# Ends of two attention layers interleaved with the fronts of their experts

### What is the reference?

```python
ctx = jnp.einsum('gqk,gkd->gqd', attn, v)
ctx = ctx.reshape(nh, b, sq, hn)
ctx = jnp.transpose(ctx, (2, 1, 0, 3)).reshape(sq * b, h)
out = ctx @ Wproj.T + bproj
...
logits = jnp.einsum('th,eh->te', x, router_w)        # layer 1's experts
act = jax.nn.silu(gate) * up                         # per expert
out = jnp.einsum('eth,te->th', out_e, combine)       # combine: router weights
```

### What was edited?

It touches only the order and the sources of the work at five places; no arithmetic of the blocks changes. (a) `SoftmaxAttention` gets two subclasses with their own engine functions. In layer 0's (`CausalAttention`), F0's `gate_pe(0, 0)`, `up_pe(0, 0)` and `logits_pe(0)` stand between the last sums, spreads and output; VectorE makes half 0's gate and remainder ahead of the reciprocal. The second spread of the last batch uses bank 6 instead of 7. (b) In layer 1's (`OpenAttention`), `out_pe` takes the list of source batches and writes blocks 0 and 1 to banks 0 to 3, so that batches 0 to 2 can be added before batch 3 is there; the last exponential goes ahead of `inv_act`; F1's splits of chunks 0 and 1 go to the end of batch 2; and half 0 of F1 is gated between the tails. (c) In F1 and F3 chunk 2's `gate_pe` for both halves stands ahead of chunk 0's `down_pe`; `silu_act` waits for the product before. (d) F3's router weights of expert 0 (chunks 0 and 1) are spread by two matmuls with a row of ones (`first_weights_pe`) and copied by ScalarE (`first_weights_act`), not loaded. (e) The output goes in three DMAs. The constants get one more memset, for that row of ones.

```diff
 # layer 0, TensorE's end (A0)
                 self.sums_pe(pe, B - 1)
+                F0.gate_pe(pe, 0, 0)
                 self.spread_pe(pe, B - 1, 0)
+                F0.up_pe(pe, 0, 0)
                 self.spread_pe(pe, B - 1, 1)
+                F0.logits_pe(pe, 0)
                 self.out_pe(pe, B - 1)
 # layer 0, VectorE's end
                 F0.gate_h_dve(dve, 0)
+                F0.low_h_dve(dve, 0)
                 self.inv_dve(dve, B - 1)
                 self.norm_dve(dve, B - 1, 0)
                 self.norm_dve(dve, B - 1, 1)
-                    F0.low_h_dve(dve, 0)
...
 # layer 1, TensorE's end (A1)
                 self.scores_t_pe(pe, B - 1, 3)
+                self.out_pe(pe, 0, range(B - 1))
                 self.mix_pe(pe, B - 1, 2)
                 self.mix_pe(pe, B - 1, 3)
                 self.sums_pe(pe, B - 1)
+                self.out_pe(pe, 1, range(B - 1))
                 self.spread_pe(pe, B - 1, 0)
                 self.spread_pe(pe, B - 1, 1)
-                    for tb in range(B):
-                        self.out_pe(pe, tb, bank[tb], lambda b: work[:, b, tb * T:tb * T + T])
+                self.out_pe(pe, 0, (B - 1,))
+                self.out_pe(pe, 1, (B - 1,))
+                self.out_pe(pe, 2, range(B))
+                self.out_pe(pe, 3, range(B))
+            def out_at(self, tb, m):
+                return bank[2 * tb + m][:, 0:T] if tb < 2 else bank[2 * tb + 1][:, m * T:m * T + T]
+            def out_pe(self, pe, tb, sources):
+                if sources[0] == 0 and tb == 0:
+                    pe.wait_ge(n_maxed, 8 * (self.first + B))
+                if sources[-1] == B - 1:
+                    pe.wait_ge(n_normed, 2 * (self.first + B) - 1 + tb // 2)
+                else:
+                    pe.wait_ge(n_normed, 2 * (self.first + B) - 2)
...
 # layer 1, ScalarE, end of the loop over b
                     self.ctx_act(act, b, 0)
...
+                    if b + 1 == B:
+                        self.exp_act(act, b, 3)
                     self.inv_act(act, b, 1)
+                    if b == B - 2:
+                        for p in (0, 1):
+                            F1.split_gu_act(act, p)
+                            F1.split_d_act(act, p)
-                self.exp_act(act, B - 1, 3)
                 self.ctx_act(act, B - 1, 1)
+                F1.tanh_act(act, 0)
 # layer 1, VectorE's end (GpSimd's gu_pool and d_pool of chunks 0, 1 move to b == B - 2 likewise)
                 self.norm_dve(dve, B - 1, 1)
-                    for tb in range(B):
-                        self.tail_dve(dve, tb, bank[tb])
+                self.tail_dve(dve, 0)
+                self.tail_dve(dve, 1)
+                F1.gate_h_dve(dve, 0)
+                self.tail_dve(dve, 2)
+                F1.low_h_dve(dve, 0)
+                self.tail_dve(dve, 3)
 # experts, TensorE (F1 and F3)
                     L.gate_up_pe(pe, 1, 1)
                     if L.name == "L3":
                         L.turn_pe(pe)
+                    L.gate_pe(pe, 2, 0)
+                    if L.name == "L3":
+                        L.first_weights_pe(pe)
+                    L.gate_pe(pe, 2, 1)
                     L.down_pe(pe, 0, 0)
+                    if L.name == "L3":
+                        pe.wait_ge(first_copied, 2)
                     L.down_pe(pe, 0, 1)
+            def first_weights_pe(self, pe):
+                pe.wait_ge(self.c_copied, 2 * self.k + 2)
+                for half in range(2):
+                    pe.matmul(bank[FIRST_BANKS[half]][:, :], one_row[0:1, :], c_t[0:1, half * HALF:half * HALF + HALF],
+                              start=True, stop=True).then_inc(first_mm, 1)
...
             def silu_act(self, act, p, half):
                 act.wait_ge(self.gate_mm, self.count(p, half))
+                if p:
+                    act.wait_ge(self.mul, self.count(p - 1, half))
...
 # the output, SyncE
-            sp.wait_ge(F3.x_done, 12)
-            sp.dma_start(out, x[:, :, :]).then_inc(out_done, 16)
+            sp.wait_ge(F3.x_done, 10)
+            sp.dma_start(out[:, :, 0:HALF], x[:, :, 0:HALF]).then_inc(out_done, 16)
+            for m in range(KC):
+                sp.wait_ge(F3.x_done, 11 + m)
+                sp.dma_start(out[:, m, HALF:N], x[:, m, HALF:N]).then_inc(out_done, 16)
```

More of the change, by code:

```diff
@@ L656, in sums_pe, with spread_bank @@
                 mm.then_inc(n_sums, 1)
+            def spread_bank(self, b, half):
+                return bank[6] if half and b + 1 == B else bank[7]
             def spread_pe(self, pe, b, half):
@@ L1469, in sp @@
                 sp.wait_ge(self.c_out, 16 * self.k + 16)
-                for p in (0, 1):
-                    self.load_c(sp, self.plain + p)
+                for p in range(self.loaded, self.plain + 2):
+                    self.load_c(sp, p)
                 for p in range(3, self.chunks + 1):
@@ L1625, in tanh_act @@
                 L = self
-                if L.early and half == 0:
+                if half == 0:
                     act.wait_ge(L.x_ready, L.x_value - B // 2)
```

544 lines of the change are left out of this document (338 added, 206 removed).

### Where does the old version spend its time?

One profiled execution on the slowest core, in us unless ns is written; L12 is line 12 of the kernel. 1 busy time (PEld: TensorE's weight loads), 2 busy tenths in 40 slices (PEclk: granted clock), 3 DMA queues, 4 the chain that ended last, 5 costly groups with the idle time before them and its releaser, 6 DMA issues.

```text
span 1154.5 us, 14826 instructions
## 1 busy us (share of the span) xinstructions
PE 966.0 (84%) x5552; PEld 706.6 (61%) x5552; DVE 845.0 (73%) x1387; ACT 477.3 (41%) x722; POOL 226.2 (20%) x259
## 2 busy tenths in 40 slices
PE   2788887799998988798986889995677888679997
PEld 2456555587876866555653767752346666558886
DVE  7778864549999996778784389978866899644444
ACT  3234334343534433355444234333534656423332
POOL 5113112122323230000101022300001222312220
PEclk9789999799999999889897899996868999979999
DMA  6000000223433321000000133231000000123331
GB/s 235 1 1 1 1 1 1 91 85 100 146 101 131 116 83 46 1 1 1 1 1 1 64 107 109 82 110 64 0 28 27 1 1 1 28 87 116 110 118 64
DMA packets 21155, 65.35 MB, mean 57 GB/s; under 512 B 3648, under 2 KB 4672, under 8 KB 20064
## 3 DMA queue, kind: packets, MB, share of 16 engines
q1 hardware_dynamic: 21088, 64.45, 17.1%
HBM read 61.68 MB, written 2.76 MB: 56 GB/s over the span
## 4 chain that ended last, share of the span: by engine, by line
PE 50%; DVE 33%; issue 9%; ACT 5%; DMA 1%; POOL 0%; DVEq 0%; SPq 0%; ACTq 0%
PE bank L1489 8%; PE bank L1490 7%; PE bank L1491 7%; PE bank L570 5%; DVE wkv_y L185 3%; PE bank L596 3%; PE bank L675 3%; DVE wkv_y L236 3%; DVE act_lo L1793 3%; DVE bank L1779 2%; DVE bank L1788 2%; PE bank L578 2%; DVE wkv_y L187 2%; PE bank L655 2%; PE bank L628 2%
## 5 line engine op out<-in xcount | busy, mean ns | idle before, releaser
L1489 PE MATMUL bank<-h_hi,w_gu_hi 128*128 128x512 f32 x416 | 169.1, 407 | 25.9 <-DVE act_lo L1793 21.4
L1490 PE MATMUL bank<-h_hi,w_gu_lo 128*128 128x512 f32 x416 | 165.2, 397 | 0.0
L1491 PE MATMUL bank<-h_lo,w_gu_hi 128*128 128x512 f32 x416 | 165.1, 397 | 0.0
L1601 ACT ACTIVATE act_s<-bank 128x512 f32<-128x512 f32 x104 | 62.0, 598 | 242.3 <-PE bank L1491 242.2
L1779 DVE TENSOR_TENSOR bank<-bank,c_rows 128x512 f32<-128x512 f32 x94 | 65.0, 692 | 85.4 <-PE bank L1491 85.4
L1489 PEld LDWEIGHTS bank<-h_hi,w_gu_hi 128*128 128x128 f32 x416 | 80.0, 192 | 53.4 <-DVE act_lo L1793 32.3
L769 ACT ACTIVATE probs<-bank 128x1536 f32<-128x1536 f32 (+1 forms) x32 | 53.1, 1660 | 112.9 <-PE bank L628 104.3
L1718 POOL TENSOR_TENSOR w_d_lo<-w_raw,w_d_hi 128x256 fp32r<-128x256 f32 x52 | 40.4, 777 | 296.6 <-ACT w_d_hi L1597 296.6
L1489 PE MATMUL bank<-act_hi,w_d_hi 128*128 128x512 f32 x208 | 83.9, 404 | 12.7 <-DVE act_lo L1793 12.3
L1713 POOL TENSOR_TENSOR w_gu_lo<-w_raw,w_gu_hi 128x512 fp32r<-128x512 f32 x52 | 71.2, 1370 | 99.7 <-ACT w_gu_hi L1592 99.7
L1491 PEld LDWEIGHTS bank<-h_lo,w_gu_hi 128*128 128x128 f32 x416 | 79.9, 192 | 17.5
(11 more groups left out here) (330 smaller groups left out, 1903.0 us busy)
## 6 DMA issues: line engine op xcount, KB each, us to landing
w_raw<-in_L_w SPq DMA_DIRECT2D x52, 384.0 KB, 3.1
c_rows<-c_L SPq DMA_DIRECT2D x28, 512.0 KB, 3.7
w_attn<-in_L_w_attn SPq DMA_DIRECT2D x3, 1280.0 KB, 6.1
c_rows<-c_L SPq DMA_DIRECT2D x6, 448.0 KB, 3.5
c_rows<-c_L SPq DMA_DIRECT2D x6, 384.0 KB, 3.4
c_rows<-c_L SPq DMA_DIRECT2D x6, 320.0 KB, 3.7
w_out<-in_L_w_out SPq DMA_DIRECT2D x3, 512.0 KB, 7.2
c_rows<-c_L SPq DMA_DIRECT2D x6, 256.0 KB, 3.7
```

The costliest lines, as they stand in the source:

```text
L1489: pe.matmul(o, w_hi, r_hi, start=start, stop=False)
L1490: pe.matmul(o, w_lo, r_hi, start=False, stop=False)
L1491: return pe.matmul(o, w_hi, r_lo, start=False, stop=stop)
L1601: act.activation(act_s[:, half, :], bank[2 * half][:, :], ACT.Silu).then_inc(self.silu, 1)
```

### How long did it take before?

| what | us |
|---|---|
| median of 3 runs (lowest to highest) | 1159.04 (1155.05 to 1160.89) |
| the profiled execution, its own time | 1156.18 |
| its span, first to last instruction | 1154.5 |
| TensorE busy | 966.0 (84%) |
| VectorE busy | 845.0 (73%) |
| ScalarE busy | 477.3 (41%) |
| GpSimd busy | 226.2 (20%) |

### Faster or slower?

Change in run time: -2.7%.

The changed kernel takes 1124.38 us (median, 1123.17 to 1127.48) against 1157.05 for the kernel before on the same chip: ratio 0.9731, interval 0.97 to 0.9763. On another chip, later, it was 1124.92 against 1154.43: 0.9739, 0.9713 to 0.9766. The forecast was 1129.5 with a range from 1120 to 1140. In the profiled executions the time fell by 32.6 us (1156.18 to 1123.60, spans 1154.5 and 1121.8); the sum had said 29.5.

The account below looks back on a forecast made before the run. It took layer 3's expert loop as bound by TensorE, layer 1's by VectorE, with gains between stages; -19 - 2 - 7.3 - 1.2 = -29.5 gave 1126.7, plus 2.9 offset 1129.5 against 1159.04, range 1120 to 1140.

Parts of the forecast that it names:

- Layer 1, -19: Layer 1's change from attention to experts and its loop: 19 us less, bounds -15 and -23.5.
- the exponential: Layer 1, batch 3's last exponential moved into ScalarE's gap of 2.02 us: sums at 617.5 instead of 621.34, 3.8 us won.
- The output ended: Layer 1's output matmuls, with blocks 0 and 1 begun early: end at 634.1, 12.9 us earlier.
- The charge for the splits: Layer 1, four splits ahead of batch 2's last exponential: a cost of 1.66 us, bounds 0 and 3.
- Chunk 2's gate, 0.2: Layer 1, chunk 2's gate ahead of the first down: 0.2 us won, since VectorE sets the pace there.
- Layer 0, -2: Layer 0's end, half 0's gate, up and logits between sums, spreads and output: 2 us less, bounds +0.5 and -3.5.
- Layer 3, -7.3: Layer 3's front, first weights spread by matmuls and gates reordered: chunk 3's gate 7.3 us earlier, bounds -5.5 and -8.5.
- Output, -1.2: Kernel's end, output in three DMAs, the last of 256 KB: 1.2 us less, bounds -0.3 and -1.7.
- The slow clock: Rival: the slow clock eats the new order in the fronts of layers 1 and 0; 1139.5 us, chance 0.20.
- Layer 1's loop didn't follow TensorE: Rival: layer 1's expert loop follows TensorE, so chunk 2's gate pays 4 us; 1125.5 us, chance 0.10.
- Half 0 is gated in time: Rival claimed the opposite: layer 1's half 0 gated late, front stays 17 us, 8 us less won; 1137.5 us, chance 0.06.
- The loops of the experts in layers 1 and 3 didn't slow down: Rival claimed the opposite: expert loops run at 1.2 GHz; 1165 us with 70 us at that level, chance 0.02.

Follow-up runs that it names:

- e4: The changed kernel with chunk 2's two gates behind the first two down projections again, in layer 1 alone; 1121.99 us, ratio 0.9721.
- f1: The changed kernel with late splits, layer 1's chunk 0 weights spread by two matmuls, and layer 0's splits and half 0 logits moved; 1122.12 us, ratio 0.9735.
- e2: The changed kernel with all 64 output instructions of layer 1 behind the two spreads, none begun ahead; 1130.76 us, ratio 0.9807.
- e3: The changed kernel with both halves of layer 1's tokens gated together, as before the change; 1132.87 us, ratio 0.9811.
- e5: The changed kernel with batch 3's last exponential behind the last gate unit's inverse steps again; 1128.13 us, ratio 0.9773.
- e1: The changed kernel with layer 1's four splits and GpSimd's four subtractions moved behind the last mix's copy; 1118.63 us, ratio 0.9706.
- e6: The changed kernel with layer 0's end ordered as before the change; 1134.18 us, ratio 0.9815.
- f4: f1 with ScalarE making chunk 0's two high parts ahead of chunk 2's split and chunk 1's second activation; 1120.56 us, ratio 0.9689.

### Why was the prediction right?

**What bounds the kernel.** Layer 3's loop carried its earlier start to the end undiminished: from the first down to the last addition it has 121.05 to 121.10 us in all kernels with the changed front. Layer 1's loop lasted 90 us before and after, so that it gave no lead back. Both readings of the earlier trace rows held for the change; that VectorE alone sets the pace of layer 1's loop is too strong for its start, as e4 and f1 show.

**Layer 1, -19: measured -19.5 and -18.7** (B and C). Its terms, on the axis of before (batch 3 stood 1.96 us later in the first profile after, so that much is taken off): the exponential starts at 612.6, forecast 612.7; the sums at 617.4, forecast 617.5, and they ran in 1.99 us, forecast 2.0. The output ended at 632.5, forecast 634.1: the 0.243 us for an output instruction, a mean over the earlier trace rows, had in it the slow first ones behind a wait; back to back they take 8.90 / 40 = 0.22. From the output's end to the turn it was 8.9 us, forecast 9.3. From the turn to the weighting it was 7.97 and 8.41, forecast 7.58: here nothing was edited, but ScalarE now has both activations of chunk 0 and their table load directly ahead of the copies, which end 2.0 us behind the turn's start instead of 1.7; between the two profiles VectorE's wait for the load differs, 3.62 and 4.07 us. The charge for the splits, 1.7 with bounds 0 and 3, was the step that failed by size: the wait was 1.64 us, as worked out, but projection 3 behind it ran 1.4 us longer at the lower clock, and batch 3 was 3.3 us later than its start (1.33 us ahead) would have put it. The prediction prices the slow clock behind the gaps of 3 us, and not behind this short wait. In the first pair the two misses of some 1.6 us each, output and splits, cancel, and so do the 0.4 us at the turn: the mechanism of each part was as told, but that their sum came out within 0.5 us is luck. Chunk 2's gate, 0.2, is 0 to 0.4 against the kernel before and 1.0 to 1.6 by e4. The parts taken out one by one (e2, e3, e5) make B longer by 19 to 23 us in all, and B had become 18.7 to 19.1 us shorter with the splits' price of 1 to 2 us by e1 in it.

**Layer 0, -2: -2.1 and -4.0.** The steps came as told: output's end 215.6 on the axis of before (215.5), gap 3.32 us (3.3), slow gates behind it, no wait of 2 us ahead of chunk 1. In the first profile the gate waited 1.11 us for GpSimd, which the prediction had excluded; ScalarE makes the splits behind half 0's high part, and they were late. It isn't in the second. The A of the other kernels with this end lies at 29.7 to 29.8, the old end's at 32.7 to 33.9 (e6 included), so 3 to 4 us is the better figure and the term was too small. The old end has more slow clock than the forecast counted (0.72 over the stretch in the kernel before, 0.70 in e6, 0.83 and 0.80 in the changed kernel). Behind the new gap the gate's first instruction took 0.79 us, and the granted clock was 0.62 from 224 to 228 us. The Trainium skill's warning on a waiting TensorE (TensorE: Matmul & The Clock Gate, section on HAM oscillation) agrees with that.

**Layer 3, -7.3: -6.8.** From the turn it is 3.57 us to the first weighting (forecast 3.3), 5.81 to the first down (5.6) and 15.65 to chunk 3's gate (15.2). The two spreads took 1.98 us, the 1.0 each that was taken between bounds.

**Output, -1.2: -0.7.** The last 256 KB land in 3.0 us instead of 3.9, not in 2.7. The Trainium skill's fixed time (DMA: Bandwidth & Descriptors, Anatomy of one DMA) is given there for transfers that GpSimd issues, and these are SyncE's; the estimate of 2.5 from it was too low, and the measurement decides. The output is cut into 560 packets instead of 144; whether that is the cause was not tried.

**The rest of the distance** from 1129.5 to 1124.38 lies outside the stretches that were changed: 3.5 us are the same-code stretches of the first pair, and 2.9 us of offset between median and profiled run were added where the changed kernel's median lies 0.8 above its own. The first was not forecast, and the second didn't hold for the changed kernel; that the time lies in the range in spite of both is owed to the range's width.

**The rivals.** The slow clock ate no more than a part of e2's and layer 0's terms; the granted clock over the span rose from 0.911 to 0.936. Layer 1's loop didn't follow TensorE for 4 us (1.0 to 1.6 by e4). Half 0 is gated in time (8.9 us from the output's end to the turn, not 17). The loops of the experts in layers 1 and 3 didn't slow down.

### What carries over to other kernels?

Work that is put ahead in an in-order queue is paid for by whoever waits for what stands behind it; look for a slot where that engine idles (here one of 7.93 us, some 40 us later), and price the slow matmuls behind a wait that a change adds, even a short one: here 1.64 us ahead of projection 3 had them, 1.24 us ahead of the sums had not. When a result is made earlier, read the queue of the next engine in the chain: f1's early weights were worth nothing while the high parts stood behind another activation in ScalarE's queue. Where the clock scatters the time of unchanged code, compare the stretch that was changed, in two profiles at least, before a difference is called a gain.

### What did the runs show of the hardware?

The same 1320 matmuls from the mixer to layer 3's logits took 229.61 to 239.15 us in fourteen profiles, with TensorE's busy time following the granted clock (0.89 with 231.57 us, 0.86 with 237.39); that is 0.8% of the kernel, more than most single edits here. The values are not spread evenly: seven of the fourteen lie at 231.4 to 232.4, three at 237.4, and the kernel before twice had the same value to 0.01 us.

VectorE's multiplication in one of layer 1's gate units took 1.58 us while GpSimd subtracted. The same instruction in e1, where the subtractions stand elsewhere, took 0.69 (changed kernel, GpSimd and VectorE, then e1):

```profile
578.23 1.26 POOL L1905 TENSOR_TENSOR w_gu_lo<-w_raw,w_gu_hi 128x512 fp32r<-128x512 f32 x1 [2.54 <-ACT w_gu_hi L1782]
...
578.46 1.58 DVE L225 SCALAR_TENSOR_TENSOR wkv_num<-wkv_y,wkv_num 128x512 f32<-128x512 f32 x1
...
573.51 0.69 DVE L225 SCALAR_TENSOR_TENSOR wkv_num<-wkv_y,wkv_num 128x512 f32<-128x512 f32 x1
```

The subtraction had begun first, and the multiplication ended 0.55 us behind it. In f1 it was the other way round: there the multiplication began 0.26 us ahead of a subtraction and kept its 0.69 us, and the subtraction took 1.56 us instead of 1.26. e1 moves ScalarE's splits as well, so this is no trial of the one thing alone.

In f1 the granted clock was 0.60 from 642 to 646 us, right behind the two matmuls with one contracted row, though TensorE had been busy 3.90 of the 4 us ahead; in f4, with the same matmuls in the same place, it stayed at 1.00 until 660. This slow stretch without a wait ahead of it isn't explained by anything read here.
